# Loads, adjacency copies and the first normalisation placed anew in a two-layer graph kernel

## The diff under test

The first normalisation and its rectification become one operation for each of four tiles on ScalarE, relu(scale x + shift), with the mean now stored negated and the shift computed by GpSimd. On ScalarE the rectifications of pair i + 1 go between the first and the second `edges_hi`, ahead of the adjacency copies. In the prologue the loads of the filter taps, columns and `bse` change places: the taps go ahead of the other weights, and `cols` and `bse` go to ScalarE's queue behind X[0], GpSimd's preparation of scalars comes first, and of the weight splits `w_lo[:, WHH:W2]` moves into the earlier group (`split_own`) while the shared taps move behind the second normalisation (`split_shared`). The core of the diff:

```diff
@@ sync
             load(1, 1)
-            sp.dma_start(cols[:], cols_in)...
-            sp.dma_start(bse[:], ...)...
+            sp.dma_start(taps[:, 1:TAPS + 1, :]..., w2_in).then_inc(weights_in[2], 16)
             sp.dma_start(w_f[:, W1:W1 + P], w1_in).then_inc(weights_in[1], 16)
...
-            sp.dma_start(taps[:, 1:TAPS + 1, :]..., w2_in).then_inc(weights_in[2], 16)
...
-                    sp.wait_ge(xn0_ready, i + 1)
+                    sp.wait_ge(h0_ready, i + 1)
@@ scalar
-            def relu_h0(n):
-                act.wait_ge(xn0_ready, n + 1)
-                act.activation(h0[:], xn0[:], ACT.Relu).then_inc(h0_ready, 1)
+            def relu_h0(n, q):
+                act.wait_ge(scale0_ready, 2 * (n + 1))
+                for t in range(TILES):
+                    last = act.activation(h0[:, t, :], X[q][:, t, :], ACT.Relu, scale=scale0[:, t:t + 1],
+                                          bias=shift0[:, t:t + 1])
+                last.then_inc(h0_ready, 1)
...
                 for b in range(2):
+                    if b == 1 and exists(i + 1):
+                        relu_h(i + 1, 1 - q)
                     act.wait_ge(edges_ready, 2 * i + b + 1)
                     act.activation(edges_hi[:, b], edges[:, b], ACT.Copy).then_inc(edges_hi_ready, 1)
                 if exists(i + 2):
                     copy_adj(i + 2, q)
-                if exists(i + 1):
-                    relu_h(i + 1, 1 - q)
...
                 if exists(i + 2):
-                    relu_h0(i + 2)
+                    relu_h0(i + 2, q)
@@ vector
-            def norm_x(n, q):
-                dve.wait_ge(scale0_ready, n + 1)
-                for t in range(TILES):
-                    last = dve.tensor_scalar(xn0[:, t, :], X[q][:, t, :], mean0[:, t:t + 1], scale0[:, t:t + 1],
-                                             ALU.subtract, ALU.mult)
-                last.then_inc(xn0_ready, 1)
...
-            norm_x(0, 0)
             measure_x(1, 1)
             combine_x(1)
...
             dve.tensor_tensor(tap_diffs[:, 0], ...).then_inc(odd_diffs_ready, 1)
-            norm_x(1, 1)
+            dve.tensor_tensor(tap_diffs[:, 1], ...).then_inc(even_diffs_ready, 1)
             residual0(0, 0)
-            dve.tensor_tensor(tap_diffs[:, 1], ...).then_inc(even_diffs_ready, 1)
             norm_x1(0, 0)
...
-                if not exists(i - 1):
-                    split_rest()
                 mask(i, q, 0)
                 if exists(i + 1):
                     norm_x1(i + 1, 1 - q)
+                if not exists(i - 1):
+                    split_shared()
                 mask(i, q, 1)
...
                                          in1=phase_sums[:], op0=ALU.mult, op1=ALU.add).then_inc(cr_ready, 1)
-                if exists(i + 2):
-                    norm_x(i + 2, q)
@@ gpsimd
                 pool.tensor_tensor(scale0[:], roots0[:, 0, :], roots0[:, 1, :], ALU.mult).then_inc(scale0_ready, 1)
+                pool.wait_ge(scale0_ready, 2 * n + 1)
+                pool.tensor_tensor(shift0[:], mean0[:], scale0[:], ALU.mult).then_inc(scale0_ready, 1)
...
             pool.wait_ge(dve_prep, 1)
-            root_x(0)
-            root_degree(0, 0)
-            pool.wait_ge(weights_in[0], 32)
-            pool.wait_ge(xn0_ready, 1)
-            bias_x(0, 0)
-            root_x(1)
-            pool.wait_ge(deg_ready, 1)
-            root_degree(1, 1)
             pool.wait_ge(weights_in[3], 32)
...
             pool.tensor_scalar(gate_bias[:, 2:3], ...).then_inc(vectors_ready, 2)
+            root_x(0)
+            root_degree(0, 0)
+            pool.wait_ge(weights_in[0], 32)
+            bias_x(0, 0)
+            pool.wait_ge(even_diffs_ready, 1)
+            root_x(1)
+            pool.wait_ge(deg_ready, 1)
+            root_degree(1, 1)
             root_x1(0)
-            pool.wait_ge(xn1_ready, 1)
+            pool.wait_ge(hT_lo_ready, 1)
             bias_x(1, 1)
...
                 if exists(i + 2):
-                    pool.wait_ge(xn0_ready, i + 3)
                     bias_x(i + 2, q)
```

More of the change, by code:

```diff
@@ L128, in build_program @@
         deg = [sb(f"deg{q}", [P, TILES]) for q in range(2)]
-        xn0 = sb("xn0", [P, TILES, P])
+        shift0 = sb("shift0", [P, TILES])
         h0 = sb("h0", [P, TILES, P])
@@ L205, in build_program @@
         tanh_r_ready, tanh_z_ready, n_ready = sem("tanh_r_ready"), sem("tanh_z_ready"), sem("n_ready")
-        stats0_ready, xn0_ready = sem("stats0_ready"), sem("xn0_ready")
+        stats0_ready = sem("stats0_ready")
         x1_ready = sem("x1_ready")
@@ L267, in _ @@
             load(1, 1)
-            sp.dma_start(cols[:], cols_in).then_inc(weights_in[3], 16)
-            sp.dma_start(bse[:], bse_in.unsqueeze(0).broadcast_to([P, FEATS])).then_inc(weights_in[3], 16)
+            sp.dma_start(taps[:, 1:TAPS + 1, :].rearrange("p k o -> p (k o)"), w2_in).then_inc(weights_in[2], 16)
             sp.dma_start(w_f[:, W1:W1 + P], w1_in).then_inc(weights_in[1], 16)
@@ L273, in _ @@
             sp.dma_start(wms[:], wms_in).then_inc(weights_in[1], 16)
-            sp.dma_start(taps[:, 1:TAPS + 1, :].rearrange("p k o -> p (k o)"), w2_in).then_inc(weights_in[2], 16)
             def step(i, q):
@@ L380, in conv @@
                         if isinstance(n, int) and n == 0:
-                            pe.wait_ge(weights_hi, 4)
+                            pe.wait_ge(weights_hi, 2)
                     if k == HALF:
@@ L393, in conv @@
                     if k == 6 * HALF + 2 * SHARED and isinstance(n, int) and n == 0:
-                        pe.wait_ge(weights_lo, 4)
+                        pe.wait_ge(weights_lo, 5)
                     if own:
@@ L447, in gates_of_h @@
                 if isinstance(n, int) and n == 0:
-                    pe.wait_ge(weights_lo, 5)
+                    pe.wait_ge(weights_lo, 4)
                 pe.wait_ge(msg_b_ready, n + 1)
@@ L542, in _ @@
             act.dma_start(X[0][:], x_pairs[0]).then_inc(x_loaded[0], 16)
+            act.dma_start(cols[:], cols_in).then_inc(weights_in[3], 16)
+            act.dma_start(bse[:], bse_in.unsqueeze(0).broadcast_to([P, FEATS])).then_inc(weights_in[3], 16)
             def copy_adj(n, q):
@@ L578, in _ @@
             copy_adj(0, 0)
-            relu_h0(0)
+            relu_h0(0, 0)
             copy_adj(1, 1)
             copy_u(0)
+            act.wait_ge(weights_in[2], 16)
+            act.activation(shared_taps_hi, shared_taps, ACT.Copy).then_inc(weights_hi, 1)
+            act.wait_ge(odd_diffs_ready, 1)
+            act.activation(diffs_hi[:, 0], tap_diffs[:, 0], ACT.Copy).then_inc(weights_hi, 1)
             act.wait_ge(weights_in[1], 64)
             act.activation(w_hi[:, W1:W2], w_f[:, W1:W2], ACT.Copy).then_inc(weights_hi, 1)
[L584 to L588, removed]
             act.wait_ge(even_diffs_ready, 1)
@@ L591, in _ @@
             relu_h(0, 0)
+            relu_h0(1, 1)
             act.wait_ge(vectors_ready, 4)
@@ L655, in measure, with combine @@
                     dve.bn_stats(stats[:, t, :], source[:, t, :]).then_inc(stats_sem, 1)
-            def combine(n, stats, parts, mean, power, stats_sem):
+            def combine(n, stats, parts, mean, sign, power, stats_sem):
                 even, odd = stats[:, :, 0:3], stats[:, :, 3:6]
@@ L663, in combine @@
                 dve.wait_ge(stats_sem, 10 * n + 6)
-                dve.tensor_scalar(mean[:], parts[:, :, 0], 0.5, None, ALU.mult).then_inc(stats_sem, 1)
+                dve.tensor_scalar(mean[:], parts[:, :, 0], 0.5 * sign, None, ALU.mult).then_inc(stats_sem, 1)
                 dve.scalar_tensor_tensor(out=parts[:, :, 3], in0=parts[:, :, 2], scalar=0.25, in1=parts[:, :, 2],
@@ L676, in combine_x @@
             def combine_x(n):
-                combine(n, stats0, parts0, mean0, powers0[:, 0, :], stats0_ready)
-            def norm_x(n, q):
-                dve.wait_ge(scale0_ready, n + 1)
-                for t in range(TILES):
-                    last = dve.tensor_scalar(xn0[:, t, :], X[q][:, t, :], mean0[:, t:t + 1], scale0[:, t:t + 1],
-                                             ALU.subtract, ALU.mult)
-                last.then_inc(xn0_ready, 1)
+                if exists(n - 1):
+                    dve.wait_ge(scale0_ready, 2 * n)
+                combine(n, stats0, parts0, mean0, -1, powers0[:, 0, :], stats0_ready)
             def residual0(n, q):
@@ L697, in residual0 @@
                 measure(X1[q], stats1, stats1_ready)
-                combine(n, stats1, parts1, mean1, power1[:], stats1_ready)
+                combine(n, stats1, parts1, mean1, 1, power1[:], stats1_ready)
             def norm_x1(n, q):
@@ L765, in _ @@
             dve.tensor_tensor(tap_diffs[:, 0], even_taps, taps[:, 2:TAPS + 2:2, :], ALU.subtract).then_inc(odd_diffs_ready, 1)
-            norm_x(1, 1)
+            dve.tensor_tensor(tap_diffs[:, 1], even_taps, taps[:, 0:TAPS:2, :], ALU.subtract).then_inc(even_diffs_ready, 1)
             residual0(0, 0)
```

(13 more changed lines are left out.)

## The program it belongs to

```python
h = jnp.maximum(_layernorm(x, axis=-1), 0.0)
x = x + _L0_gnn_ref(h, adj, W0, b0)      # D^-1/2 adj D^-1/2 (h W0) + b0, D = adj.sum(axis=1)
h = jnp.maximum(_layernorm(x, axis=-1), 0.0)
x = x + _L1_gnn_ref(h, adj, ...)         # the mask argument is adj

def _L1_gnn_ref(x, mask, ...):
    xc = jnp.transpose(x, (0, 2, 1))
    h = relu(_bn(_conv1d(xc, conv1_w, 0), ...))        # 1 tap
    h = _bn(_conv1d(h, conv2_w, 8), ...)               # 17 taps
    x_conv = jnp.transpose(relu(h + xc), (0, 2, 1))
    s = x @ w_se.T + b_se                              # 3 features
    A = jnp.exp(-dist(s, s)) * mask                    # squared distances
    msg = relu(x @ w_msg.T + b_msg)
    x_in = concatenate([x_conv, A @ msg], axis=-1)
    gi, gh = x_in @ w_ih.T + b_ih, x @ w_hh.T + b_hh   # r, z, n parts
    r, z = sigmoid(gi_r + gh_r), sigmoid(gi_z + gh_z)
    n = tanh(gi_n + r * gh_n)
    return (1.0 - z) * n + z * x
```

## Where the time went without the edit

| | |
|---|---|
| time, median of 3 runs | 442.55 us (441.16 to 442.75) |
| the profiled execution, its own time | 442.88 us |
| its span in the profile | 440.9 us |
| TensorE busy | 401.8 us (91%) |
| VectorE busy | 320.5 us (73%) |
| ScalarE busy | 233.8 us (53%) |
| GpSimd busy | 194.8 us (44%) |
| granted TensorE clock | 0.988 |
| chain that ended last | PE 40%, DVE 32%, issue 11%, ACT 9%, POOL 6% |
| DMA | 19.00 MB, mean 43 GB/s |

### Profiler output for the unedited kernel

The page is one execution under the profiler, slowest core; times in us unless marked ns, Lnnn a source line. Parts: engine busy times, 40 slices in busy tenths (PEclk is TensorE's granted clock), DMA queues, the critical chain, the costliest instruction groups (busy, mean ns, idle before and its releaser), DMA issues.

```text
span 440.9 us, 8151 instructions
## 1 busy us (share of the span) xinstructions
PE 401.8 (91%) x2732; PEld 369.5 (84%) x2732; DVE 320.5 (73%) x877; ACT 233.8 (53%) x517; POOL 194.8 (44%) x204
## 2 busy tenths in 40 slices
PE   7697998989989898998989899898989989899894
PEld 6687897978979797897979789797978979799792
DVE  4779497785959778595977859587785958766644
ACT  3654365654546565454655545465555546555441
POOL 3745245362534536253463625346362544634210
PEclk9998899999999999999999999999999999999998
DMA  8320021030301103030110303011030300000000
GB/s 262 139 71 2 0 58 40 1 97 0 95 0 56 39 0 95 0 95 0 57 38 0 95 0 95 0 46 49 0 95 0 95 0 26 1 13 12 1 24 24
DMA packets 26926, 19.00 MB, mean 43 GB/s; under 512 B 1440, under 2 KB 26656, under 8 KB 26784
## 3 DMA queue, kind: packets, MB, share of 16 engines
q1 hardware_dynamic: 26384, 18.56, 13.9%
q10 hardware_dynamic: 528, 0.26, 0.2%
HBM read 14.62 MB, written 4.19 MB: 43 GB/s over the span
## 4 chain that ended last, share of the span: by engine, by line
PE 40%; DVE 32%; issue 11%; ACT 9%; POOL 6%; DVEq 0%; ACTq 0%; POOLq 0%
PE psum L303 11%; PE psum L304 10%; PE psum L305 10%; DVE stats L655 5%; ACT adjT L552 5%; POOL rstd L911 5%; PE psum L405 4%; DVE X L692 4%; PE psum L362 3%; DVE xn L703 3%; DVE z_part L796 2%; DVE msg_b L818 2%; DVE edges L812 2%; DVE OUT L806 2%; ACT hT L566 2%
## 5 line engine op out<-in xcount | busy, mean ns | idle before, releaser
L958 POOL TENSOR_TENSOR h_minus_n<-hT,n_gate 128x512 f32<-128x512 f32 x15 | 19.1, 1270 | 85.0 <-ACT n_gate L575 85.0
L627 ACT ACTIVATE edges_hi<-edges 128x512 fp32r<-128x512 f32 x32 | 20.2, 632 | 58.6 <-DVE edges L812 58.6
L303 PE MATMUL psum<-hT_hi,w_hi 128*128 128x512 f32 x64 | 27.7, 432 | 20.8 <-ACT hT L566 20.8
L682 DVE TENSOR_SCALAR xn<-X,mean,scale 128x128 f32<-128x128 f32 x64 | 32.9, 573 | 17.5 <-POOL scale L901 17.4
L405 PE MATMUL psum<-c_lo,w_hi 128*128 128x256 f32 x288 | 41.3, 288 | 0.5 <-POOL c_lo L966 0.5
L405 PE MATMUL psum<-c_hi,w_hi 128*128 128x256 f32 x288 | 40.0, 292 | 1.1 <-ACT c_hi L603 1.1
L405 PEld LDWEIGHTS psum<-c_hi,w_hi 128*128 128x128 f32 x288 | 36.6, 188 | 2.1 <-ACT c_hi L603 1.3
L405 PEld LDWEIGHTS psum<-c_lo,w_hi 128*128 128x128 f32 x288 | 36.9, 190 | 0.8 <-POOL c_lo L966 0.8
L405 PE MATMUL psum<-c_hi,w_lo 128*128 128x256 f32 x288 | 37.2, 283 | 0.0
L863 DVE SCALAR_TENSOR_TENSOR rg<-tanh_r,half_ghn 128x512 f32<-128x512 f32 x16 | 11.1, 692 | 35.8 <-ACT tanh_r L642 35.8
L966 POOL TENSOR_TENSOR c_lo<-c,c_hi 128x512 fp32r<-128x512 f32 x16 | 19.3, 1208 | 39.8 <-DVE yT L799 35.3
(11 more groups left out here) (140 smaller groups left out, 1184.9 us busy)
## 6 DMA issues: line engine op xcount, KB each, us to landing
ADJ<-in_adj SPq DMA_DIRECT2D x32, 256.0 KB, 3.0
X<-in_x SPq DMA_DIRECT2D x15, 256.0 KB, 3.6
out_y<-OUT SPq DMA_DIRECT2D x15, 256.0 KB, 2.4
taps<-in_w SPq DMA_DIRECT2D x1, 1088.0 KB, 6.7
w_f<-in_wih SPq DMA_DIRECT2D x1, 384.0 KB, 4.3
X<-in_x ACTq DMA_DIRECT2D x1, 256.0 KB, 4.0
out_y<-OUT SPq DMA_DIRECT2D x2, 128.0 KB, 1.9
w_f<-in_whh SPq DMA_DIRECT2D x1, 192.0 KB, 4.0
```

What stands on the lines that cost most here:

```text
L303: pe.matmul(out, lh, rh, start=first, stop=False)
L627: act.activation(edges_hi[:, b], edges[:, b], ACT.Copy).then_inc(edges_hi_ready, 1)
L682: last = dve.tensor_scalar(xn0[:, t, :], X[q][:, t, :], mean0[:, t:t + 1], scale0[:, t:t + 1], ALU.subtract, ALU.mult)
```

## Timing with the edit

Run time went down by 4.6%.

| | before | after |
|---|---|---|
| time, median | 442.65 us (4 runs) | 422.21 us (4 runs, 421.77 to 422.53) |
| ratio | | 0.9538, 95% interval 0.9506 to 0.957 |
| span of the profiled execution | 440.9 us | 419.9 us (its own time 421.77 us) |
| TensorE busy | 401.8 us (91%) | 397.8 us (95%) |
| VectorE busy | 320.5 us | 285.4 us |

The page of the changed kernel: span and busy times, the granted TensorE clock in 40 slices, and the chain that ended last by engine.

What follows compares the result with a forecast made beforehand. TensorE was taken to bound the steady part, busy 401.8 of 440.9 us. The terms summed as 442.55 - 20.8 + 2.1 - 2.5 = 421.3, stated as 422 us for a further small wait, range 416.5 to 430.

Steps and rivals of the forecast that it cites:

- The whole wait goes: 14 x 1.49 = 20.8 us.: Steady steps: with both rectifications before the second edges_hi and the copies, TensorE's wait for hT disappears, saving 20.8 us.
- Given back: a stall of 0 to 0.3 us at the xc products, 2 us.: Steady steps: the later second edges_hi delays xc_lo, stalling the xc products by say 0.15 us, x 14 = 2 us.
- The step of the argument that mattered more: Steady steps, VectorE: the first normalisation, now gone, stood between cr and xc_lo and no longer delays xc_lo; no separate size.
- ScalarE's four rectifications cost nothing.: Steady steps: four ScalarE rectifications replace one in a stretch where ScalarE waits for TensorE, at no cost.
- In the prologue I take 2.5 us.: Prologue: scalar preparation leaves the place before the first rstd, filter load starts earlier, a weight split leaves: 2.5 us gained.
- The sum.: Whole kernel: 442.55 - 20.8 + 2.1 - 2.5 = 421.3 us, stated as 422 because a further small wait is likely.
- a further small wait: Whole kernel: another small wait was likely to surface, so the sum of 421.3 us was stated as 422.
- The way to slower: Steady steps: late second edges_hi holds VectorE's row, gates stall about 1.8 us each, giving 446.8 us; chance of slower 0.03.

## Review

### Why the prediction was right, and where three of its terms were not

The main cause of the measured outcome: TensorE no longer stands idle in each steady step for the second rectification of the next pair. With both steady parts of the change and the old prologue the kernel took 416.5 us in place of 442.5, and the steady step 23.98 us in place of 25.75. Neither of the two parts does it alone. With the rectifications moved alone it took 464.9 us, with the normalisation moved to ScalarE alone 442.4 us.

**"The whole wait goes: 14 x 1.49 = 20.8 us."** Right in mechanism, too small in size: the steady step lost 1.78 us, about 25 us for 14. The idle time of the trace is counted from the modelled end of the matmul before. In the kernel before:

```profile
...
223.60 1.12 PE L405 MATMUL psum<-cs_hi,w_lo 128*128 128x256 f32 x8
...
226.59 0.40 PE L304 MATMUL psum<-hT_hi,w_lo 128*128 128x512 f32 x1
...
```

The last eight convolution products started 0.12 us apart but are each shown 0.28 us long, so 0.16 us of the wait lie under the last one; and the second product after the wait, at 226.59, started 0.33 us behind the first in place of 0.23. With the 1.54 us shown in this step, 1.54 + 0.16 + 0.10 is 1.80 us. The Trainium skill says in "Perfetto Trace Analysis", section "Tensor Engine Instruction (MATMUL, LD_WEIGHTS)", that a matmul's end is an estimate and not observed; these rows agree.

**"Given back: a stall of 0 to 0.3 us at the xc products, 2 us."** It did not appear. In a steady step of the changed kernel `xc_lo` ended at 217.37 and its products started at 217.77. I had the end of `xc_lo` 0.8 us too late against the transposes that feed hT. Of that 0.31 us are `edges_lo`, taken at the 1.00 us that it took beside GpSimd's work, where it now took 0.69; the rest is spread over the rectifications, `xc_hi` and the hand-overs, each a little shorter than I took it. The step of the argument that mattered more was right: the normalisation between `cr` and `xc_lo` had to go. Left there it made TensorE idle 2.43 us a step; put behind `xc_lo` it left a wait of 0.40 us before the last products, 426.1 us in all.

**"ScalarE's four rectifications cost nothing."** Right. They take 1.64 us in place of 0.62, and the operation behind them still waited 0.66 us for TensorE. By the Trainium skill, "ScalarE: Activation LUTs", section "What ACT_TABLE_LOAD costs", an operation with scale and bias given as numbers takes 186 ns + 0.833 ns for each element of a partition, and each of the two that comes from a column adds about 93 ns. For 128 elements that gives an estimate of 479 ns; the trace has a mean of 483.

**"In the prologue I take 2.5 us."** Wrong, and of the wrong sign. I counted it as a gain that the scalar preparation would leave the place before the first inverse root of the second normalisation. But it held nothing up there: in the kernel before it had ended at 18.24 us, and GpSimd then stood idle for 1.26 us until VectorE's input to the root came. The root itself did get shorter, 1.01 us in place of 2.08. And I did not see that in its new place the preparation stands before the first roots and waits for two loads, the later of which, `bse`, landed at 8.8 us. GpSimd did the first pair's roots from 6.6 us in the kernel before, and from 11.5 in the changed one: about half of the delay is the wait for `bse`, the other half the 2.5 us of the preparation. The first rectified tiles came 4 us late, TensorE's clock fell while it idled, so that the first aggregation took 3.51 us in place of 1.99, and layer two of the first pair began at 28.31 us in place of 24.71. With that one order undone the kernel took 417.9 us in place of 422.2, and with the whole old prologue 416.5. This start varies between traces: 24.4, 24.7 and 26.9 us in the three with the old prologue and VectorE's first normalisation, 23.2 and 23.5 in the two with the old prologue and ScalarE's. So the medians are the firmer measure: 5.7 us lost where 2.5 were to be won.

**The sum.** That 422.2 was measured where 422 was forecast is luck, since the errors cancel: the steady parts gave 25.9 us where I had a net 18.7 for them, 7.2 more, and the prologue was 8.2 us worse than I had it. The 0.7 us I kept for a further small wait, of which the steady steps show none, covers most of the rest.

**The way to slower** that the prediction named, VectorE's row up to `xc_lo` holding the gates for longer than the wait that went, did not happen: with the second `edges_hi` late, `xc_lo` was still 0.4 us early. The same row does hold the gates if the rectifications are moved alone, since the normalisation then still stands in it. That took 464.9 us, where I had 446.8 for a stall of 1.8 us: it was 2.4 us, and the clock fell too.

### What to carry to other kernels

When one engine's list is reordered to end a wait, follow what is pushed back through every other engine's program order: here the adjacency copies fed a root, a scale and a normalisation that stood in front of an unrelated operand, and the same reordering was worth +22 or -26 us by whether that normalisation was there. Price a wait of TensorE by the length of the repeated step, not by the idle column. And before preparation is moved ahead of the first useful work, look at when the last of its loads lands and how long it takes itself.

### What the runs showed of the hardware that was not expected

- After idle stretches of TensorE of 2.4 us, once a step, its clock fell: in every other step of the run with the early rectifications alone the products behind the wait were spaced by 0.43 us in place of 0.23, and the step took 28.0 in place of 26.7 us. The wait of 1.5 us in the kernel before left the steady steps at a clock of 1.00. The length of one idle stretch does not tell what follows: in the prologue of the kernel before TensorE was idle for 3.6 us and then ran at 1.00, and in the prologue of the changed kernel with the first pair's roots put ahead of the scalar preparation it was idle for 2.5 us and then ran at 0.51.
- Two small loads (7 KB and 1.5 KB) that were issued on ScalarE's queue at 1.26 and 1.81 us: the second landed at 8.8 us, 7.0 us after its issue, where it took 4.5 us on SyncE's queue in the kernel before. In the same stretch the issue of the filter load took 1.69 us and in another run 1.84 us; before, it took 0.43. What ties these together was not tried.
